# Moving loads at the edges of a three-stage vision layer: patches, attention weights, expert rows

### What does this kernel compute?

```python
# embedding: 196 patches of 16x16, each with its own 192x256 weights
decoded = einsum('bcnp,nfp->bcnf', x_patched, decode_weights) + decode_biases
h = einsum('bcnf,nc->bnf', decoded, merge_weights) + merge_biases
# attention, 6 heads, on layernorm(h)
Q, K, V = x @ Wq, x @ Wk, x @ Wv              # Q, K rotated by cos, sin tables with decay
scores = einsum('bihd,bjhd->bhij', Q, K) * 128**-0.5 * decay_mask
g = groupnorm(scores @ V) * gn_weight + gn_bias
h = h + (g * silu(x @ Wg)) @ Wo
# switch of 8 experts, on layernorm(h); a token over the capacity is passed through
probs = softmax(xf @ switch_w + switch_b); routes = argmax(probs)
h_e = gelu(buf @ w1 + b1); o = h_e @ w2 + b2
out = where(keep, o[routes, rank], xf) * max(probs)
h = h + out
```

### What does the change do?

Five pairs of patches instead of four are issued ahead of the wait for the bias rows. The ring of patches is allocated outside the embedding, and the weights and constants of attention lie in it; the query/key weights and the cosine and sine tables are loaded into its first three buffers within the embedding, once the third product of the last round is done. The three blocks end without GpSimd's drain. At the end of attention the tables of the experts are loaded ahead of the fill, the row index of the first group is read ahead of the weight loads, and the rows are issued ahead of the two biases; in the experts' loop each load is issued in the order rows, weights, biases, as before. The diff is cut where names of buffers only change.

```diff
@@ -36,6 +36,7 @@
 
 RING = 7
 PARTS = 3
+PIXELS, WEIGHTS = 2 * C * KC * B, 2 * KC * D
 ROUNDS = HALF // RING
 
 G = 256
@@ -177,7 +178,50 @@
         chain.link(dve.scalar_tensor_tensor(out=y, in0=t, scalar=1.5, in1=y, op0=ALU.add, op1=ALU.mult))
 
 
-def tokenize(nc, a, h_dram, bias_dram, xT):
+class AttentionWeights:
+
+
+    def __init__(self, ctx, nc, ring):
+        def part(slot, at, *shape):
+            n = math.prod(shape)
+            assert at + n <= (RING - slot) * ring.shape[2]
+            dims = " ".join("abcd"[:len(shape)])
+            flat = ring[:].rearrange("p s x -> p (s x)")[:, slot * ring.shape[2] + at:slot * ring.shape[2] + at + n]
+            return flat.rearrange(f"p ({dims}) -> p {dims}", **dict(zip("abcd", shape)))
+
+        self.qk_in, self.others_in = (ctx.enter_context(nc.semaphore(name)) for name in ("qk_weights_in", "weights_in"))
+        self.wqk, self.cos_t = part(0, 0, 2 * NP, 3, 128), part(0, 18 * NP * 128 // 3, 2, N)
+        self.sin_t, self.wo = part(2, 0, 2, 2, N), part(2, 4 * N, NP, E + D)
+        self.wv = part(3, 0, 3, H * DV + E)
+        self.mask = part(3, 3 * (H * DV + E), H, WIDE)
+        self.wg = part(3, 3 * (H * DV + E) + H * WIDE, 2, 3, 128)
...
+        self.gate = part(3, 3 * (H * DV + E) + H * WIDE + 768, 2, NP, 2, N)
+
+    def load(self, sp, a, name, dst, signal):
+        dims = " ".join("abcd"[:len(dst.shape) - 1])
+        sizes = dict(zip("abcd", dst.shape[1:]))
+        sp.dma_start(dst, a[name].rearrange(f"p ({dims}) -> p {dims}", **sizes)).then_inc(signal, 16)
+
+    def load_qk(self, sp, a):
+        self.load(sp, a, "Wqk", self.wqk, self.qk_in)
+        self.load(sp, a, "c_cos", self.cos_t, self.qk_in)
+        self.load(sp, a, "c_sin", self.sin_t, self.qk_in)
+
+    def load_others(self, sp, a):
+        self.load(sp, a, "Wv", self.wv[:, :, 0:H * DV], self.others_in)
+        self.load(sp, a, "c_mask", self.mask, self.others_in)
+        self.load(sp, a, "Wg", self.wg, self.others_in)
+        self.load(sp, a, "Wo", self.wo[:, :, E:], self.others_in)
+
+
+def tokenize(nc, a, h_dram, bias_dram, xT, patches, early):
 
     with ExitStack() as ctx:
         def sb(name, shape, dt=F32):
...
@@ -226,7 +267,7 @@
 
             return next(d for d in range(1, RING + 1) if banks_of[(s - d) % RING] == banks_of[s])
 
-        block = ctx.enter_context(nc.Block())
+        block = ctx.enter_context(nc.Block(no_gpsimd_drain=True))
 
         @block.sync
         def _(sp):
@@ -249,14 +290,13 @@
             load(0, 0)
             sp.dma_start(ident[:], a["c_ident"]).then_inc(const_in, 16)
             sp.dma_start(halves[:], a["c_halves"]).then_inc(const_in, 16)
-            load(1, 1)
-            load(2, 2)
-            load(3, 3)
+            for s in range(1, 5):
+                load(s, s)
 
             sp.wait_ge(bias_kept, 16)
             for s in range(RING):
                 load_bias(s, s)
-                if s >= 4:
+                if s >= 5:
                     load(s, s)
 
             def refill(r, s):
@@ -279,6 +319,8 @@
                     store_rooted(*before(r - 1, s, 2))
             for s in range(RING - 2, RING):
                 store_rooted(ROUNDS - 2, s)
+            sp.wait_ge(multiplied, (ROUNDS - 1) * RING + 3)
+            early.load_qk(sp, a)
             for s in range(RING):
                 store_rooted(ROUNDS - 1, s)
             for s in range(RING):
@@ -576,19 +618,24 @@
         self.weights_in = [sem(f"ffn_weights_in{s}") for s in range(S)]
         self.ident_in, self.tables_in = sem("ident_in"), sem("search_tables_in")
 
-    def load_rows(self, sp, z_dram, groups, g):
+    def row_of(self, sp, groups, g):
+        return sp.value_load(groups[0:1, g:g + 1, 1], min_val=0, max_val=ZROWS - G)
+
+    def load_rows(self, sp, z_dram, r, g):
         s, n = g % SLOTS, (G if g < WHOLE else 128)
-        r = sp.value_load(groups[0:1, g:g + 1, 1], min_val=0, max_val=ZROWS - G)
         sp.dma_start(self.rows[:, s, 0:n // 128],
                      z_dram[bass.ds(r, n)].rearrange("(t p) f -> p t f", p=128)).then_inc(self.rows_in[s], 16)
 
     def load_weights(self, sp, a, groups, g):
         s, landed = g % SLOTS, self.weights_in[g % SLOTS]
-        e = sp.value_load(groups[0:1, g:g + 1, 0], min_val=0, max_val=E - 1)
-        sp.dma_start(self.w1[:, s], a["w1"][bass.ds(e, 1)].rearrange("o p f -> (o p) f")).then_inc(landed, 16)
-        sp.dma_start(self.w2[:, s], a["w2"][bass.ds(e, 1)].rearrange("o p m f -> (o p) m f")).then_inc(landed, 16)
-        sp.dma_start(self.b1[:, s], a["b1"][bass.ds(e, 1)].rearrange("o p m -> (o p) m")).then_inc(landed, 16)
-        sp.dma_start(self.b2[:, s], a["b2"][bass.ds(e, 1)].rearrange("o p f -> (o p) f")).then_inc(landed, 16)
+        self.e = sp.value_load(groups[0:1, g:g + 1, 0], min_val=0, max_val=E - 1)
+        sp.dma_start(self.w1[:, s], a["w1"][bass.ds(self.e, 1)].rearrange("o p f -> (o p) f")).then_inc(landed, 16)
+        sp.dma_start(self.w2[:, s], a["w2"][bass.ds(self.e, 1)].rearrange("o p m f -> (o p) m f")).then_inc(landed, 16)
+
+    def load_biases(self, sp, a, groups, g):
+        s, landed = g % SLOTS, self.weights_in[g % SLOTS]
+        sp.dma_start(self.b1[:, s], a["b1"][bass.ds(self.e, 1)].rearrange("o p m -> (o p) m")).then_inc(landed, 16)
+        sp.dma_start(self.b2[:, s], a["b2"][bass.ds(self.e, 1)].rearrange("o p f -> (o p) f")).then_inc(landed, 16)
 
     def load_tables(self, sp, a):
         sp.dma_start(self.ident[:, 0], a["c_ident"]).then_inc(self.ident_in, 16)
@@ -596,7 +643,7 @@
         sp.dma_start(self.tid[:, 0], a["c_tid"]).then_inc(self.tables_in, 16)
 
 
-def attend(nc, a, h_dram, z_dram, xT, prob, count, groups, plan, first):
+def attend(nc, a, h_dram, z_dram, xT, prob, count, groups, plan, first, early):
     with ExitStack() as ctx:
         def sb(name, shape, dt=F32):
             return ctx.enter_context(nc.sbuf_tensor("att_" + name, shape, dt))
...
@@ -681,12 +713,11 @@
         plan_in, ends_ready, filled = sem("plan_in"), sem("ends_ready"), sem("filled")
         chain_sem, alone = sem("att_chain"), sem("att_alone")
 
-        block = ctx.enter_context(nc.Block())
-        qk_loads = [(wqk, "Wqk"), (cos_t, "c_cos"), (sin_t, "c_sin")]
-        loads = [(wv[:, :, 0:H * DV], "Wv"), (mask, "c_mask"), (wg, "Wg"), (wo[:, :, E:], "Wo"), (gnw, "gn_w"),
-                 (gnb, "gn_b"), (sw, "sw"), (swb, "sb"), (block64, "c_block"), (earlier, "c_before"), (tid, "c_tid"),
-                 (expert, "c_expert"), (pick, "c_pick"), (count, "c_region"), (centre, "c_centre"), (woT, "Wo_T")]
-        QK_IN, ALL_IN = 16 * len(qk_loads), 16 * len(loads)
+        block = ctx.enter_context(nc.Block(no_gpsimd_drain=True))
+        loads = [(gnw, "gn_w"), (gnb, "gn_b"), (sw, "sw"), (swb, "sb"), (block64, "c_block"), (earlier, "c_before"),
+                 (tid, "c_tid"), (expert, "c_expert"), (pick, "c_pick"), (count, "c_region"), (centre, "c_centre"),
+                 (woT, "Wo_T")]
+        QK_IN, ALL_IN = 16 * 3, 16 * (4 + len(loads))
 
         def live(q):
 
@@ -728,9 +759,8 @@
                 sp.dma_start(t[:], src).then_inc(signal, 16)
 
             load_x(0, 0)
-            for t, name in qk_loads:
-                load_flat(t, name, qk_weights_in)
             load_x(1, 1)
+            early.load_others(sp, a)
             for t, name in loads:
                 load_flat(t, name, weights_in)
             sp.wait_ge(ones_made, 1)
@@ -751,14 +781,17 @@
             next_residual(PAIRS - 1, 1)
             for dst, src in plan.loads:
                 sp.dma_start(dst, src).then_inc(plan_in, 16)
+            sp.wait_ge(x_in[1], 16 * (PAIRS // 2))
+            first.load_tables(sp, a)
             mark_empty(sp, range(0, E // 2))
 
             sp.wait_ge(pairs_planned, 1)
+            r = first.row_of(sp, groups, 0)
             first.load_weights(sp, a, groups, 0)
-            first.load_tables(sp, a)
             sp.wait_ge(filled, 16 * (E + 1))
             sp.wait_ge(rows_out, 64 * PAIRS)
-            first.load_rows(sp, z_dram, groups, 0)
+            first.load_rows(sp, z_dram, r, 0)
+            first.load_biases(sp, a, groups, 0)
 
         @block.tensor
         def _(pe):
@@ -1460,8 +1493,9 @@
         @block.sync
         def _(sp):
             def load(g, s):
-                first.load_rows(sp, z_dram, groups, g)
+                first.load_rows(sp, z_dram, first.row_of(sp, groups, g), g)
                 first.load_weights(sp, a, groups, g)
+                first.load_biases(sp, a, groups, g)
 
             def load_limit(g, s):
                 e = sp.value_load(groups[0:1, bass.ds(g, 1), 0], min_val=0, max_val=E - 1)
@@ -1892,8 +1926,10 @@
         xT = ctx.enter_context(nc.sbuf_tensor("xT", [128, 2, B, N], F32))
         plan = Plan(ctx, nc, a)
         first = FirstLoads(ctx, nc, xT[:].rearrange("p c b n -> p (c b n)"))
-        tokenize(nc, a, h_dram, bias_dram, xT[:])
```

(34 more changed lines are left out.)

### What does the profiler show before the change?

The page is one execution under the profiler, slowest core; times in us unless marked ns, Lnnn a source line. Parts: engine busy times, 40 slices in busy tenths (PEclk is TensorE's granted clock), DMA queues, the critical chain, the costliest instruction groups (busy, mean ns, idle before and its releaser), DMA issues.

```text
span 1930.0 us, 35904 instructions
## 1 busy us (share of the span) xinstructions
PE 1798.4 (93%) x12250; PEld 1249.4 (65%) x12250; DVE 1407.0 (73%) x4210; ACT 739.0 (38%) x1800; POOL 1005.0 (52%) x702
## 2 busy tenths in 40 slices
PE   6878779999999999999999999999938999999998
PEld 3444446666666666666666666666627888888887
DVE  6888825777778778778777778777765777576664
ACT  4666613332333333333333333333313443444444
POOL 0000047677777777777776777777731222254442
PEclk9777779999999999999999999999978999999999
DMA  8999740000000000000000000000026565578765
GB/s 342 411 392 392 287 130 22 24 31 28 28 31 28 29 31 28 29 31 29 28 31 28 28 31 28 29 31 28 25 58 231 182 198 180 181 235 249 222 211 183
DMA packets 134836, 228.64 MB, mean 118 GB/s; under 512 B 35472, under 2 KB 103065, under 8 KB 134528
## 3 DMA queue, kind: packets, MB, share of 16 engines
q1 hardware_dynamic: 118704, 204.48, 31.2%
q0 software_dynamic: 14592, 20.88, 3.3%
q10 hardware_dynamic: 1360, 1.00, 0.2%
HBM read 181.11 MB, written 36.59 MB: 113 GB/s over the span
## 4 chain that ended last, share of the span: by engine, by line
PE 72%; DVE 9%; issue 2%; SPq 1%; DMA 1%; POOL 1%; ACT 0%; ACTq 0%; DVEq 0%; POOLq 0%
PE pj L770 19%; PE pj L778 10%; PE ffn_o L1712 10%; PE s_bank L840 8%; PE m_bank L874 7%; PE ffn_h L1695 7%; PE o_bank L854 5%; PE ffn_h L1699 4%; DVE att_rot L1133 3%; DVE prob L1261 2%; DVE att_lst L1231 2%; PE ffn_x L1683 1%; DVE att_row L1234 1%; POOL att_rot L1059 0%; DMA att_sin_t<-in_c_sin 0%
## 5 line engine op out<-in xcount | busy, mean ns | idle before, releaser
L1051 POOL TENSOR_TENSOR att_swapped<-att_swapped,att_sin_t 128x784 f32<-128x784 f32 x192 | 355.0, 1849 | 411.0 <-ACT att_swapped L964 410.2
L1059 POOL TENSOR_TENSOR att_rot<-att_rot,att_swapped 128x784 f32<-128x784 f32 x192 | 355.6, 1853 | 66.0 <-DVE att_rot L1133 60.5
L770 PE MATMUL pj<-att_x,att_wqk 128*128 128x392 f32 x768 | 299.5, 513 | 10.3 <-DMA att_sin_t<-in_c_sin 10.3
L964 ACT ACTIVATE att_swapped<-pj 128x784 f32<-128x784 f32 x192 | 158.0, 823 | 374.9 <-PE pj L778 293.4
L840 PEld LDWEIGHTS s_bank<-att_rot 64*128 64x128 f32 (+1 forms) x3072 | 211.6, 162 | 60.2 <-issue 9.5
L1808 POOL DMA_INDIRECT out<-ffn_y,ffn_token x105 | 106.1, 1010 | 256.2 <-DVE ffn_y L1558 240.0
L1782 ACT ACTIVATE xT<-ffn_h,xT 128x256 f32<-128x256 f32 (+1 forms) x342 | 130.7, 459 | 260.5 <-PE ffn_h L1699 259.4
L1143 DVE TENSOR_TENSOR att_sm<-s_bank,att_mask 128x528 f32<-128x528 f32 x192 | 135.7, 707 | 119.8 <-PE s_bank L840 112.9
L840 PE MATMUL s_bank<-att_rot 64*128 64x196 f32 (+1 forms) x3072 | 211.3, 276 | 5.4 <-POOL att_rot L1059 5.4
L1712 PE MATMUL ffn_o<-xT 128*128 128x192 f32 x1260 | 215.5, 327 | 0.1
L1133 DVE TENSOR_TENSOR att_rot<-pj,att_cos_t 128x784 f32<-128x784 f32 x192 | 186.0, 969 | 39.2 <-ACT att_swapped L964 37.8
(11 more groups left out here) (192 smaller groups left out, 2729.9 us busy)
## 6 DMA issues: line engine op xcount, KB each, us to landing
tok_patches<-in_patches SPq DMA_DIRECT2D x98, 768.0 KB, 7.3
xT<-in_w SPq DMA_DIRECT2D x114, 576.0 KB
att_x<-xT SPq DMA_DIRECT2D x32, 392.0 KB, 2.8
h_rows<-tok_hs SPq DMA_DIRECT2D x98, 96.5 KB, 6.7
xT<-dispatched SPq DMA_DIRECT2D x48, 196.0 KB, 2.5
att_hres<-h_rows SPq DMA_DIRECT2D x32, 193.0 KB
xT<-in_b SPq DMA_DIRECT2D x57, 96.0 KB
ffn_fix_rows<-dispatched SPq DMA_DIRECT2D x24, 196.0 KB, 2.6
```

Source lines behind the costliest of these rows:

```text
L770: ins = pe.matmul(out(side), lhs(side, slice(0, 128), 1 - side, side), rhs(side, slice(0, 128), 1 - side, side), start=first, stop=not first)
L964: act.activation(swapped[:, n % 2].rearrange("p t i n -> p t (i n)"), pj[QK_SLOT[n]][:, ::-1, 0:2 * N], ACT.Copy).then_inc(qk_swapped, 1)
L1051: pool.tensor_tensor(swapped[:, n % 2], swapped[:, n % 2], sin_t[:, n % 2].unsqueeze(2).broadcast_to([128, 2, 2, N]), ALU.mult).then_inc(q ...
L1059: pool.tensor_tensor(dst, dst, swapped[:, n % 2], ALU.add).then_inc(qk_rotated, 1)
```

### How long did it take before?

| | |
|---|---|
| time, median of 3 | 1931.37 us (1930.88 to 1931.81) |
| profiled execution | 1931.93 us, span 1930.0 us |
| PE, DVE, ACT, POOL busy | 93%, 73%, 38%, 52% |
| DMA rate in the first 40th of the span | 342 GB/s |
| TensorE idle in 241 to 265 us | 12.86 of 24.00 us busy, granted clock 0.71 |
| last store issued by GpSimd | at 1923.11 us |

### What was expected?

Embedding was taken as bound by VectorE, attention and experts by TensorE, all unmoved; at start, seams and end +2.0 - 5.4 - 1.0 - 0.5 = -4.9 us gave 1926.5 us, range 1923.5 to 1929.7.

### Did it help?

Run time stayed within half a per cent, down by 0.34%.

The changed kernel takes 1924.88 us (median of 11 runs, 1921.99 to 1929.38), the kernel before 1931.67 us beside it. The ratio is 0.9966, with a 95% interval from 0.9958 to 0.9973: 6.6 us less (5.2 to 8.1). The forecast was 1926.5 us, in a range from 1923.5 to 1929.7. The runs of the changed kernel lie wider apart (7.4 us) than those of the kernel before beside them (3.3 us); 27 runs of the kernel before, beside the first experiments, span 5.8 us.

The account below looks back on a forecast made before the run.

Parts of the forecast that it names:

- Seam between embedding and attention: Embedding to attention: query/key loads hidden behind the last products, so TensorE no longer waits for the sine table; 5.4 us less.
- The way to lose that was feared: Embedding's end: early weights ahead of its last stores give back 5.4 us; with late bias rows 1932.0 us; slower: chance 0.03.
- Drain at the end: End of the program, after the last store: leaving out GpSimd's drain was credited with 0.5 us less, an estimate.
- the two inner seams: Between the stages: the drains inside overlap other waits; no gain was credited for them.
- Fifth patch ahead of the bias rows: Start of the embedding: bias rows wait for the patch on the same queue, delaying the first product; 2.0 us more.
- Rows of the first expert group: Attention to experts: early row index about 0.6 us, tables and biases out of the way some 0.4; 1.0 us less.

Follow-up runs that it names:

- the first experiments: Four kernels, each putting one part of the change alone into the kernel before; measured 1926.22, 1925.93, 1932.48 and 1930.88 us.

### Why the total came out right, and which terms did not

The change was forecast to take 4.9 us off, to 1926.5 us; it took 6.6 us off (ratio 0.9966, 0.9958 to 0.9973), to 1924.88 us. The main cause of the measured gain is two parts, each shown alone: with only the drain of GpSimd at the program's end left out the kernel took 1926.22 us, 4.2 us less by its ratio of 0.9978, and with only the query/key weights and their tables loaded in the embedding 1925.93 us, 5.0 us less by 0.9974. The forecast had the second and hardly the first.

- **Seam between embedding and attention: forecast 5.4 us, right in its mechanism.** TensorE had waited until 250.24 us for the sine table, 9.18 us behind SyncE's first load of attention. It now starts 3.80 us behind it, released by the ones that VectorE writes, as forecast: 5.4 us (in the four kernels that load the query/key weights late it starts 8.83 to 9.18 us behind). Not all of it reaches the first scores. Measured from that load they come 17.29 us later instead of 21.98, so 4.7 us are left (kernel before first, then the changed one).

```profile
263.04 1.18 PE L840 MATMUL s_bank<-att_rot 64*128 64x196 f32 x16 [1.90 <-POOL att_rot L1059]
```

```profile
258.56 1.18 PE L873 MATMUL s_bank<-att_rot 64*128 64x196 f32 x16 [1.89 <-POOL att_rot L1092]
```

The forecast overlooked the clock: in the first 4.76 us of attention TensorE was granted 0.62 on average before, after 10.27 us of waiting, and 0.50 (its 1.2 GHz level) after, though it had waited for only 5.16 us. The difference, 0.12 x 4.76 us, is 0.6 us at full clock, most of what is missing. TensorE reaches the second group of these products (L770, now L803) 5.46 us after its start instead of 4.76, and from there the first scores take 8.03 and 8.04 us, so the loss lies in this stretch. The stretches from TensorE's start, before first, then after (start and end, length, busy time and count of PE, PEld, DVE, ACT and POOL, granted clock, DMA share, GB/s):

```profile
250.24:255.00 4.76, 4.76 (x12) 2.05 (x12) 0.00 (x0) 0.54 (x1) 0.00 (x0) 0.62 1.04 403
```

```profile
245.07:249.83 4.76, 4.76 (x10) 2.33 (x12) 0.00 (x0) 0.16 (x1) 0.00 (x0) 0.50 1.01 383
```

In the first 4.76 us the four kernels with the early weights (query/key weights and tables loaded in the embedding) were granted 0.50 to 0.52, the four without 0.55 to 0.64. Why the clock rose later is not shown by these runs. The way to lose that was feared, that the early weights hold up the embedding's last stores and give back the whole 5.4 us, did not come: from ScalarE's last copy of the embedding to SyncE's next load it is 0.33 to 0.66 us in the four kernels with the early weights and 0.28 to 0.42 us in the four without.

- **Drain at the end: forecast 0.5 us, measured 4.4 us.** This is the term that was mis-sized. I had seen that the last scatter, GpSimd's indirect store of result rows, begins at 1923.11 us and the span ends at 1930.0 us, and put the 6.9 us down to the scatter's landing and the program's end.

```profile
1923.11 0.98 POOL L1808 DMA_INDIRECT out<-ffn_y,ffn_token  x1 [3.53 <-DVE ffn_y L1558]
```

The same trace already spoke against that: its last bytes move before 1925.0 us, and in the 5.0 us from there to the end no transfer moves and no engine is busy. The five profiles of kernels that drain at the end have 6.87 to 6.95 us from the last scatter's begin to the end, the three that don't have 2.46 to 2.51 us. Put back into the changed kernel, the drain alone takes it to 1929.37 us. At the two inner seams it costs nothing that shows, as forecast: GpSimd's work in the embedding ends at about 8 us, and its last scatter in attention some 8 us ahead of the experts' first operation, so a drain of 4.4 us would be over when the others arrive. From the embedding's last copy to the next load it is 0.28 to 0.66 us in the five kernels that drain there and 0.33 to 0.63 us in the three that don't. Leaving out an inner drain alone was not run.

- **Fifth patch ahead of the bias rows: forecast 2.0 us lost, too much at the first product.** It did move back, but by less: over four profiles with the fifth patch it begins at 16.44 us on average, over four without at 15.64. The bias rows were there 2.0 to 2.8 us after their issue instead of 1.4 to 1.6, and not a whole patch (2.3 us by the forecast) later. The forecast charged nearly the whole patch, as if transfers were still running when the rows are issued at 14.08 us; but before the change they had all but run out by then, at 25 GB/s from 14.0 to 14.5 us, and with the fifth patch (the changed kernel) they ran at 430 GB/s there. So part of the patch was moved in time that had been empty. The Trainium skill, page DMA: Bandwidth & Descriptors, section Queues, rings and completion order, says that on each DMA engine descriptors are consumed in ring order; this case agrees in direction: the bias rows share SyncE's queue with the patch and land 0.4 to 1.4 us later behind it. At the end of the embedding the four kernels with the fifth patch issue the next load at 240.91 to 242.16 us, the four without at 240.47 to 241.06, on average 0.7 us apart, about what the first product lost; three of the four also carry the early weights. With the fifth patch alone the kernel took 1932.48 us, from 1.2 us less to 2.3 us more than before: its time by itself does not exclude 2.0 us. So it cost at most 2.3 us, and brought nothing that can be seen.

- **Rows of the first expert group: forecast 1.0 us gained, missed.** The step that failed was to take the row load's 3.06 us as fixed and to move only its start. Times here count from the plan's begin, VectorE's first step of dividing the tokens into groups at the end of attention. The early read did take away its 0.6 us: from the landing of the fill (stores into the free space behind each expert's tokens) to the rows' issue 0.72 us became 0.16 in the changed kernel. But with this part alone (tables ahead of the fill, row index early, rows ahead of the biases) the kernel took 1930.88 us, from 2.5 us less to 1.0 more than before; its rows were issued 11.46 us after the plan's begin instead of 13.04, and landed 5.00 us later instead of 3.06. In the changed kernel with the row index read behind the weights it was 11.83 and 4.57, in the changed kernel itself 12.79 and 3.25. From the plan's begin to the first use the kernels with the new order took 16.07, 16.49, 16.35 and 16.42 us, those with the old order 16.13, 15.82, 17.76 and 17.20: 0.4 us less on average, inside the spread of the old order. The fill (nine stores of 196 KB), two weight loads of 576 KB and the rows share one stretch of transfers, in which the DMA engines are 90 to 96% busy (from 2 to 14 us after the plan's begin, all eight profiles), and its length, not the place of the rows in it, sets their landing. That is the reading of these rows; a kernel with a smaller fill was not tried.

Two errors made the forecast gain too small: 0.5 instead of 4.4 us for the drain, and 2.0 charged for a smaller loss at the fifth patch. Two made it too large: 1.0 for the expert rows, which gained next to nothing, and the 0.7 us lost to the lower clock. Partly they cancelled. That is why a total within 1.6 us came from a list in which only the largest term was sized well, and it is luck in part: the drain alone, sized rightly, would have moved the forecast to 1922.6 us, below its range. Between the two profiled executions the 6.9 us are made up of 4.7 at the seam to attention and 4.4 behind the last scatter, less 0.7 that attention took longer, 1.3 that the experts took longer and 0.2 by which attention's first load came later. The 1.3 us belong to that execution: from the first use of expert rows to the last scatter it took 471.1 us, in the other seven profiles 468.8 to 469.8, among them the changed kernel with only the row index read moved (468.9). The parts measured alone add up to 9.4 us with an uncertainty of 3.8, the whole is 6.6 us; whether they hinder each other is left open by these runs.

### What carries over to other kernels?

At the end of a program measure the time from the last data instruction to the end of the span, and ask what lies in it: GpSimd's drain showed no cost at the inner barriers, where GpSimd had stopped work some 8 us or more ahead of the others, and 4.4 us where GpSimd finished last. At a seam, hiding a load is worth the time to the next releaser, here the writing of a constant by another engine, and less if TensorE then stays at the lower clock for longer (5.4 us became 4.7). As far as these runs show, a load moved ahead in an already filled queue gains only if its transfer, and not just its issue, has room to go earlier.

### What did the runs show that was not expected?

- Leaving out GpSimd's drain behind a last indirect store saved 4.4 us (6.87 to 6.95 us from that store's begin to the end of the span, against 2.46 to 2.51 us), though no row of the profile shows the drain itself and nothing is moved in the last 5.0 us of the kernel before.
- The seam with the expert rows varies by 1.9 us between profiles whose code there is the same: 15.82, 16.13, 17.20 and 17.76 us from the plan's begin to the first use of the rows.
- From the first scores to the plan's begin, the four kernels with attention's weights in the ring of patches took 1174.9, 1174.9, 1175.4 and 1178.5 us, the four without 1174.1 to 1174.3 us. In the one of 1178.5 us TensorE's granted clock was 0.98 there, in the others 0.99. What causes the rest was not found; if it belongs to the change, it takes back 0.7 us or more of the gain.
